# Causal attention with gated output: one VectorE instruction per slot of maxima, their two parts by GpSimd, one normalisation for both halves

### What does this kernel compute?

```python
# x: (2, 1024, 512); 32 heads of 16
xn = layernorm(x)
q, k, v = split(clip(xn @ w_qkv.T, -8, 8))
q, k = LN(q) * q_w + q_b, LN(k) * k_w + k_b          # over all 512 columns
scores = q @ k.T / 4 + slope[h] * (pos_k - pos_q)     # -inf where pos_k > pos_q
attn = softmax(scores) @ v
s = attn @ w_out.T
g = silu(xn @ W.T + bias + sum_n lora_n(xn))
out = x + s * g
```

### What does the change do?

Each slot of maxima is reduced by one instruction over both of its banks instead of one for each bank. This is not done where the slot's first bank is the last of the ring (slots 1, 6 and 13 of a pass) and for the slot that holds four pieces (slot 14); there two instructions stay, and count as one. One counter `red_out` stands for both banks, and `red_done` counts slots instead of banks, so both banks of a slot are handed over and given back together. VectorE only joins the second half's maxima (`top1`); GpSimd makes their two parts, no longer negated, and the constant rows of kT that multiply them are set to -1 instead of 1. The two halves of the output are normalised by one reciprocal and one product.

```diff
@@ -570,7 +571,7 @@
                 pool.wait_ge(consts, 13)
                 put(mask_q[0][:, :], 2, 1, 1.0)
                 quad_in.convert_alibi(pool)
-                pool.memset(ones[:, :], 1.0).then_inc(quad_in.ones_set, 1)
+                pool.memset(ones[:, :], -1.0).then_inc(quad_in.ones_set, 1)
                 quad_in.low_rows(pool)
                 pool.sem_inc(turner.qk_lo, turner.LO0)
                 for i in range(2):
...
@@ -817,6 +818,7 @@
         oT = [sb(f"oT{i}", [P, CW], F32) for i in range(2)]
         top = sb("top", [P, 2, 2, SB + 4], F32)
+        top1 = sb("top1", [P, 2, 2, 4], F32)
         mcol = [sb(f"mcol{i}", [P, 2, 2, 2, 4], F32R) for i in range(2)]
         mrow = [sb(f"mrow{i}", [32, P], F32) for i in range(2)]
         inv = sb("inv", [P, 2 * 4, QH], F32)
...
@@ -828,9 +830,10 @@
         loaded, LOADS, LOADED0 = quad_in.loaded, quad_in.SEM, quad_in.POSITIONS
         v_filled = sem("v_filled")
         v_copied = sem("v_copied")
-        red_out = [sem(f"red_out{g}") for g in range(2)]
+        red_out = sem("red_out")
         red_done = sem("red_done")
-        m_chain = sem("m_chain")
+        m_joined = sem("m_joined")
+        m_high = sem("m_high")
         m_cols = [sem(f"m_cols{c}") for c in range(2)]
         m_in = [sem(f"m_in{c}") for c in range(2)]
         rows_out = sem("rows_out")
...
@@ -938,20 +941,49 @@
                 for k in range(2, turner.UP):
                     turner.gpsimd(pool, *turner.last_pair(k))
+                def split(c, quad):
+
+                    m = top1[:, :, :, :] if c else top[:, :, :, 0:4]
+                    hi, lo = (mcol[c][:, :, :, x, :] for x in range(2))
+                    pool.tensor_copy(hi, m).then_inc(m_high, 1)
+                    pool.wait_ge(m_high, 2 * quad + c + 1)
+                    pool.tensor_tensor(lo, m, hi.bitcast(F32), ALU.subtract).then_inc(m_cols[c], 1)
+
+                def splits(n, left, before, after):
+
+                    for r in range(NRED):
+                        if r == TURN_R or not has_slot(left, r) or not before <= RED_AT[r] < after:
+                            continue
+                        quad, k = slot_at(r)
+                        if left == LAST or k not in (END0, END1):
+                            continue
+                        slot = red_base(n, left) + count(left, "red", RED_AT[r]) // 2
+                        if k == END0:
+                            pool.wait_ge(red_done, slot + 1)
+                        else:
+                            pool.wait_ge(m_joined, n + quad + 1)
+                        pool.sem_inc(unit_seen, 1)
+                        split(0 if k == END0 else 1, n + quad)
+
                 def step(n, s, i, left):
                     if left >= 1:
                         if left < FIRST:
                             pool.wait_ge(pv_done, unit_number(n - 2, 0, NU1) + PV0)
                         copy_v(n + 1, (s + 1) % BUFS)
+                    done = 0
                     for u in range(NU):
+                        if u == NU - 1 or is_diag(u):
+                            here = PLACES if u == NU - 1 else EXP_AT[u, unit_pairs(u) - 1]
+                            splits(n, left, done, here)
+                            done = here
                         if has_unit(left, u) and is_diag(u):
                             pool.wait_ge(exp_done, exp_number(n, left, EXP_AT[u, unit_pairs(u) - 1]) + 2)
                             pool.sem_inc(unit_seen, 1)
                             pool.affine_select(out=prob[u % NPROB][:, :, 0:P], in_=prob[u % NPROB][:, :, 0:P], compare_op=ALU.is_ge,
                                                fill=0.0, base=0, pattern=[[0, QH], [1, P]], channel_multiplier=-1).then_inc(masked, 1)
                     if left == LAST:
-                        pool.wait_ge(red_done, 2 * red_base(n, left) + count(left, "red"))
+                        pool.wait_ge(red_done, red_base(n, left) + count(left, "red") // 2)
                         stage(pool, 0, 0, 0)
                 steps(pool, step)
...
@@ -1034,7 +1066,7 @@
                             if uses[-1] == 2 * HEAD:
                                 pe.wait_ge(exp_done, 1)
                             else:
-                                pe.wait_ge(red_done, uses[-1] + 1)
+                                pe.wait_ge(red_done, uses[-1] // 2 + 1)
                         if at % RING == HRING:
                             pe.wait_ge(turner.qk_full, turner.UP * TILES + turner.FULL0)
...
@@ -1044,7 +1076,7 @@
                     if kind == "exp":
                         pe.wait_ge(exp_done, exp_base(before, of) + count(of, "exp", back) + 1)
                     else:
-                        pe.wait_ge(red_done, 2 * red_base(before, of) + count(of, "red", back) + 1)
+                        pe.wait_ge(red_done, red_base(before, of) + count(of, "red", back) // 2 + 1)
                 def maxima_slot(s, pieces, banks, free):
...
@@ -1072,14 +1104,11 @@
                                 free(g)
                             mm = pe.matmul(banks[g][:, x * w:(x + 1) * w], qT[s][rows, p, qb * P:(qb + 1) * P],
                                            kT[s][rows, p, kc * CW:kc * CW + w], start=not several, stop=not diag or several and x == n - 1)
-                            if x == n - 1 and (several or not diag):
-                                mm.then_inc(red_out[g], 1)
                     if diag and not several:
                         for j in range(2):
                             for g in range(2):
                                 mm = mask(j, g, banks[g][:, w - P:w], P, False, j == 1)
-                                if j == 1:
-                                    mm.then_inc(red_out[g], 1)
+                    mm.then_inc(red_out, 1)
                 def exponents(n, s, left, u, j):
...
@@ -1123,12 +1152,12 @@
                         bank_free(n, left, at)
                         if left == FIRST:
-                            pe.transpose(ring[at % RING][:, 0:P], ident[:, :], ident[:, :]).then_inc(red_out[c], 1)
+                            mm = pe.transpose(ring[at % RING][:, 0:P], ident[:, :], ident[:, :])
                             continue
                         pe.wait_ge(o_taken, 2 * n + 1 + c)
                         for b in range(4):
                             mm = pe.transpose(ring[at % RING][:, b * P:(b + 1) * P], oT[c][:, b * P:(b + 1) * P], ident[:, :])
-                        mm.then_inc(red_out[c], 1)
+                    mm.then_inc(red_out, 1)
                 def turn_out_weights(n, left, r):
                     pe.wait_ge(wo_in, 16)
...
@@ -1197,76 +1226,71 @@
             @block.vector
             def _(v):
-                def maxima(slot, banks, pieces):
+                def maxima(slot, at, pieces):
+
                     p, qb, kc = pieces[0]
                     w, n, e = piece_cols(qb, kc), len(pieces), SB * kc + qb - 4 * kc
-                    for g in range(2):
-                        v.wait_ge(red_out[g], slot + 1)
-                        src = banks[g][:, 0:n * w]
+                    pair = at % RING + 1 < RING and n < 4
+                    v.wait_ge(red_out, slot + 1)
+                    for g in [slice(0, 2)] if pair else [slice(g, g + 1) for g in range(2)]:
+                        src = psum[:, (at + g.start) % RING:(at + g.start) % RING + g.stop - g.start, 0:n * w]
                         if n == 1:
-                            dst = top[:, g, p, e:e + 1]
+                            dst = top[:, g, p, e]
                         elif n == 2:
-                            dst, src = top[:, g, :, e], src.rearrange("r (p w) -> r p w", p=2)
+                            dst, src = top[:, g, :, e], src.rearrange("r g (p w) -> r g p w", p=2)
                         else:
-                            dst, src = top[:, g, :, 0:SB + 1:SB], src.rearrange("r (p e w) -> r p e w", p=2, e=2)
-                        v.tensor_reduce(dst, src, AX.X, ALU.max).then_inc(red_done, 1)
-
-                def split(c, chain, slots):
-
-                    v.wait_ge(red_done, 2 * slots)
-                    if c == 1:
-                        v.tensor_tensor(top[:, :, :, 4:8], top[:, :, :, 4:8], top[:, :, :, 8:12], ALU.max).then_inc(m_chain, 1)
-                        chain += 1
-                        v.wait_ge(m_chain, chain)
-                    m = top[:, :, :, 4 * c:4 * c + 4]
-                    hi, lo = (mcol[c][:, :, :, x, :] for x in range(2))
-                    v.tensor_scalar(hi, m, -1.0, None, ALU.mult).then_inc(m_chain, 1)
-                    v.wait_ge(m_chain, chain + 1)
-                    v.scalar_tensor_tensor(out=lo, in0=m, scalar=-1.0, in1=hi.bitcast(F32), op0=ALU.mult, op1=ALU.subtract)\
-                     .then_inc(m_cols[c], 1)
-
-                def normalise(n, slot, banks):
-                    for c in range(2):
-                        v.wait_ge(red_out[c], slot + 1)
```

(68 more changed lines are left out.)

### What did one profiled run look like?

How to read it: one execution, slowest core, us unless ns; L and a number is a source line. 1 busy time by engine, 2 the same in 40 slices (tenths; PEclk the granted TensorE clock), 3 DMA queues, 4 the chain that set the end, 5 groups by cost and what they waited for, 6 DMA issues and landing times. The chain is left out here.

```text
span 763.4 us, 16804 instructions
## 1 busy us (share of the span) xinstructions
PE 719.7 (94%) x5263; PEld 446.5 (58%) x5263; DVE 569.2 (75%) x1085; ACT 429.4 (56%) x906; POOL 153.2 (20%) x247
## 2 busy tenths in 40 slices
PE   3799999999996699999999999999999999977997
PEld 3688888888883355454455555445454544432886
DVE  1666566666658678998999899899989989930565
ACT  3203333334234167777787787778778777766432
POOL 4001212222225012112122212211221221111120
PEclk8799999999997589999999999999999999999899
DMA  9502324232285762463266236326524622010344
GB/s 304 192 14 83 119 90 127 86 131 81 96 158 146 124 101 48 56 96 73 32 87 87 46 56 94 61 35 94 80 43 67 96 58 39 3 57 17 111 163 150
DMA packets 43804, 68.70 MB, mean 90 GB/s; under 512 B 10060, under 2 KB 27676, under 8 KB 43716
## 3 DMA queue, kind: packets, MB, share of 16 engines
q1 hardware_dynamic: 43700, 65.05, 40.1%
q0 software_dynamic: 64, 3.15, 1.0%
HBM read 44.90 MB, written 24.12 MB: 90 GB/s over the span
## 5 line engine op out<-in xcount | busy, mean ns | idle before, releaser
L1212 DVE TENSOR_REDUCE top<-psum 128x1 f32<-128x512 f32 (+3 forms) x608 | 360.7, 656 | 31.5 <-PE psum L1059 14.3
L1001 ACT ACTIVATE prob<-psum 128x512 f32<-128x512 f32 (+1 forms) x512 | 256.0, 583 | 98.7 <-PE psum L1094 98.3
L1111 PE MATMUL psum<-prob,vq 128*32 128x512 f32 (+3 forms) x1536 | 165.2, 502 | 1.9 <-POOL prob L951 1.5
L1094 PE MATMUL psum<-qT,kT 63*128 63x512 f32 (+3 forms) x768 | 156.0, 405 | 5.4 <-DMA qT<-mrow 3.9
L1073 PE MATMUL psum<-kT,qT 60*128 60x512 f32 (+3 forms) x768 | 156.5, 415 | 4.3 <-DVE top L1212 3.5
L1094 PEld LDWEIGHTS psum<-qT,kT 63*128 63x128 f32 x768 | 80.8, 188 | 129.4 <-DVE top L1212 61.6
L951 POOL TENSOR_SCALAR_AFFINE_SELECT prob<-prob 128x512 f32<-128x512 f32 x128 | 81.2, 634 | 365.1 <-ACT prob L1001 247.8
L1073 PEld LDWEIGHTS psum<-kT,qT 60*128 60x128 f32 x768 | 82.6, 193 | 35.8 <-DVE top L1212 10.4
L1059 PE MATMUL psum<-mask_k,mask_q 64*128 64x128 bf16 (+1 forms) x704 | 77.2, 274 | 3.1 <-DVE top L1212 1.9
L337 POOL TENSOR_TENSOR part<-full,part 128x512 fp32r<-128x512 f32 x32 | 41.2, 1289 | 191.1 <-ACT part L333 191.0
L665 PE MATMUL psum<-wt_hi,xT_hi 128*128 128x512 f32 x256 | 73.1, 407 | 1.2 <-DVE wt_lo L748 1.2
(11 more groups left out here) (92 smaller groups left out, 575.6 us busy)
## 6 DMA issues: line engine op xcount, KB each, us to landing
kT<-k_scratch SPq DMA_DIRECT2D x96, 128.0 KB
qT<-q_scratch SPq DMA_DIRECT2D x96, 128.0 KB
q_scratch<-part SPq DMA_DIRECT2D x32, 256.0 KB, 2.2
k_scratch<-part SPq DMA_DIRECT2D x32, 256.0 KB, 2.2
xt<-_attn_hidden_states_dram SPq DMA_DIRECT2D x16, 256.0 KB, 2.7
xc<-_attn_hidden_states_dram SPq DMA_DIRECT2D x16, 256.0 KB, 2.8
out_dram<-y SPq DMA_DIRECT2D x16, 256.0 KB, 2.0
z_all<-in_L_attn_w_qkv_dram SPq DMA_DIRECT2D x2, 1024.0 KB, 6.5
```

Source lines behind the costliest of these rows:

```text
L1001: act.activation(prob[u % NPROB][:, 2 * j + g, 0:w], src[:, 0:w], ACT.Exp).then_inc(exp_done, 1)
L1094: mm = pe.matmul(ring[(at + g) % RING][:, k * w:(k + 1) * w], kT[s][rows, p, kb * P:(kb + 1) * P], qT[s][rows, p, q0:q0 + w], start=True, ...
L1111: mm = pe.matmul(out_t[32 * h:32 * h + 32, q0 - CW * c:q0 - CW * c + w], vq[s][:, kb, h, :], prob[u % NPROB][:, h, 0:w], start=(u == first ...
L1212: v.tensor_reduce(dst, src, AX.X, ALU.max).then_inc(red_done, 1)
```

### How long did it take before?

| | |
|---|---|
| time, median of 3 runs | 769.41 us (768.26 to 791.15) |
| profiled execution, its own time | 765.16 us |
| its span | 763.4 us |
| TensorE busy | 719.7 us (94%) |
| VectorE busy | 569.2 us (75%) |
| ScalarE busy | 429.4 us (56%) |
| GpSimd busy | 153.2 us (20%) |
| VectorE, reductions of the maxima (L1212) | 360.7 us, 608 instructions, 656 ns each |
| passes of the middle stage | 16, the full ones 27 us each |

### What did the forecast say?

TensorE was taken to set the pace, VectorE close behind. About 2 us of VectorE's work per pass lay nearly all off the path; shorter bank waits gave perhaps 0.3 us per pass, 5 us over 16: 765 us, range 755 to 773.

### Did it help?

New time over old: 1.0214, so slower.

The kernel after takes 786.09 us (median of 4 runs, 785.14 to 787.24). Its ratio to the kernel before is 1.0214, 95% interval 1.0183 to 1.0246: slower, clear of the noise, while the interval leaves open whether by more or less than 2%. The profiled execution after has a span of 785.5 us, 22.1 us more than before.

What follows compares the result with a forecast made beforehand.

Steps and rivals of the forecast that it cites:

- That TensorE sets the pace and VectorE's work is off its path: Steady pass: TensorE works 27.0 of 27 us, VectorE 24.7; about 2 us saved on VectorE, nearly all off the path.
- What the joint reduction saves: VectorE's maxima: joining two banks saves some 65 ns, not 150; 15 of 19 slots joined, 1.0 us a pass.
- That the first bank's later return lies in slack: Pair's first bank: free half a microsecond later, a few tenths of a microsecond against the change, mostly in slack.
- The other side, 780 us: TensorE waits about 0.5 us a pass for GpSimd's parts, as much for paired banks: 780 us; slower by over 2%: 0.06.
- The joint normalisation: VectorE's output step: normalising at once saves the fixed part of one reciprocal and one product, some 0.4 us.

Runs made afterwards that it cites:

- 12 slots joined: Kernel before with one reduction over both banks in 12 of the 15 slots; slots 7, 8 and 16 keep two instructions, a release each: 1.0285 of before.

### Why was the prediction wrong?

It said 765 us (755 to 773) and no change; the kernel took 786.09 us, 1.0214 of before.

**Main cause.** VectorE gives back the first bank of a slot only together with the second, about half a microsecond later (a joint reduction ends 1.22 us after it begins, the first of two ended after 0.68), and TensorE, which has no time to spare there, stands at that bank. In a ring of seven banks used in pairs, a slot's first bank is nearly always the next user's second bank, wanted at once. With only the release made late in the same 15 slots, two instructions per slot as before and each with its own start, a pass took 28.18 us against 26.91; with these slots joined and nothing else changed 28.4; with the whole change 28.39. Fifteen passes of 1.48 us more are the whole 22.1 us of the span.

The banks at which the whole change loses its 1.48 us were found by laying its matmuls over those of before: 0.62 us at the first bank of slot 6 and 0.29 at that of slot 13, 0.52 at the first bank of the output's two, 0.14 at that of slot 0. Slots 6 and 13 still have two instructions; they lose because the change counts slots instead of banks. The 15 joined slots, when they alone are changed, lose as much at other banks, of slots 7, 8 and 16 above all (1.10 of 1.48 us), where the whole change loses 0.04. At slot 6 the first bank has been read at 512.27 us, TensorE's product for it starts at 512.92, just after the second reduction's end at 512.87. So runs show that late release costs this much, and the trace of the whole change shows it at its own banks; a run with slots 6 and 13 alone late is missing.

**That TensorE sets the pace and VectorE's work is off its path: right.** With the maxima's parts moved to GpSimd alone, VectorE had 24.15 us of work in the stretch of 27 instead of 24.71, and the pass became 0.16 us shorter (26.75 us against 26.91); the kernel took 0.9966 of before (interval 0.9916 to 1.0017).

**What the joint reduction saves: right.** The prediction had 65 ns for a pair, from instructions that follow each other every 600 ns. After the change one instruction over 1024 elements takes 1221 ns, against 600 + 683 = 1283 for the two: 62 ns. The Trainium skill, "Vector Engine (DVE) Microarchitecture Reference", section "Measured stream behaviour on trn2", gives about 75 ns per instruction after overlap and 1.04 ns per column; the trace comes near both, with the 62 ns and with 538 ns for the second 512 elements, 1.05 each. VectorE's work in a pass fell from 24.64 to 22.94 us, 1.7 where the prediction had about 2. Nothing of this reached the end, since VectorE was not what the pass waited for.

**That the first bank's later return lies in slack: the step that failed.** The prediction named the half microsecond and put it under "mostly in slack", because the waits named after VectorE lay under the product with v. That looked at the bank of the *first* matmul of a pair, which follows a long product. It did not follow the ring to the *second* bank. There the half microsecond was not covered: in the whole change TensorE becomes 0.62 us later at the first bank of slot 6, and late release alone made a pass 1.27 us longer. In the slot where the wait is plainest, slot 10, the products of its two banks start 0.09 us apart before, and 0.81 us with the late release (the first then runs early, so this is more than what it costs). Before, TensorE was busy for 27.0 and VectorE for 24.7 of 27 us, and the hand-overs between them left less than half a microsecond at these banks.

**The other side, 780 us: right direction and half of the reason.** It charged TensorE with 0.5 us for the parts from GpSimd and as much for banks released in pairs. With the parts made by GpSimd and nothing else changed, a pass was 0.16 us shorter. The banks released in pairs, those of the output among them, cost the whole 1.48 us, three times the term.

**The joint normalisation was counted as a saving of 0.4 us a pass.** It is the same fault once more: 691 ns for one product over both halves, behind a reciprocal of 357, instead of a first half that was done after 256 + 425. Alone it made a pass 0.57 us longer (27.48 us) and the kernel 1.0233 of before (interval 1.0141 to 1.0325). The three parts of the change do not add up: the joint reductions' 1.49, the normalisation's 0.57 and the 0.16 gained with GpSimd make 1.90 us a pass, and together they cost 1.48, although the whole change also gives back slots 6 and 13 late. The traces show where the difference lies: the normalisation's loss is there in full (0.52 us), that of slots 7, 8 and 16 is not. A TensorE that is already late may find their banks ready; that was not tested by itself.

### What carries over to other kernels?

Joining two instructions that each free a buffer saves the fixed part of one and holds the first buffer for the length of the other: here 62 ns against 540. Before joining, follow each buffer of the ring to its next user and ask whether that user takes it first or second, and how close behind its partner; with an odd ring and pairs, the first buffer of one is the second of another. Look at the counters as well: here two slots that kept their two instructions lost 0.91 us a pass because both were released by one count. Where, as here, one engine is busy for over nine tenths of a stage beside another that is busy all the time, handing over early and in small pieces was worth more than the work it cost.

### What did the runs show of the hardware?

TensorE has stops for which no edit shows a reason. In four of the eight profiles it stood still for 3.9 to 6.4 us with nothing that the profile shows to wait for, always where a new turn of the loop over three passes begins, at one to three of its three returns: seven stops in 24 returns. The timeline of TensorE with joint reductions alone:

```profile
364.59 0.41 PEld L1094 LDWEIGHTS psum<-qT,kT 63*128 63x128 f32 x2 [5.52 <-issue]
364.60 0.91 PE L1094 MATMUL psum<-qT,kT 63*128 63x512 f32 x2 [5.26 <-issue]
...
366.10 1.51 PE L1111 MATMUL psum<-prob,vq 128*32 128x384 f32 x8
...
368.81 0.64 PE L1111 MATMUL psum<-prob,vq 128*32 128x256 f32 x8
```

and the waits of TensorE with 12 slots joined (total, times, longest):

```profile
PE psum L1095 <- issue: 16.9, 3, 6.4
```

During the 5.26 us of idle the granted clock fell to half of full, 1.2 instead of 2.4 GHz, and stayed there for 6.8 us, the last 3.9 of them with TensorE at work: the product of eight with 384 columns takes 1.51 us, where it takes 0.85 in an ordinary pass. The stop and the slower stretch together made the pass 6.7 us longer (35.1 against 28.4 us). The Trainium skill, "TensorE: Matmul & The Clock Gate", section "What's actually happening", says that the throttled state is the default and that activity releases it; the trace agrees, the clock fell while TensorE stood idle and came back once it worked again.

With every stop go DMA packets that carry instructions. The queue's row of the page, of before and of the kernel with 12 slots joined (packets, MB, share of 16 engines):

```profile
q8 instruction: 22, 0.36, 0.2%
...
q8 instruction: 49, 0.80, 0.5%
```

It has 22 packets in the four profiles without a stop, 31 in the two with one, 40 with two and 49 with three: nine more for each. In the trace with joint reductions alone the nine lie between 350 and 440 us, the first at 359.4 us, as TensorE falls idle; in that of before the queue moves nothing from 360 to 590 us. So TensorE's instructions seem to be loaded again in a turn that begins with a stop, and to stay at hand in the others; why they do in one execution and not in another is open. The profiles of before and of after have no such stop, so the comparison of the two does not rest on it.
